# A graph layer's last stage: edge and self weights read from PSUM, and moments, roots and scales made for two steps at a time

## The diff under test

- The edge and self weights are written without the "+ 1", transposed to [partition, tile, head], into the same buffers' memory (`edge_w` in `hE`, `self_w` in `hD`). Two tensor_scalars go.
- The two multiplies of a step (weighting, self term) become scalar_tensor_tensor: (weight + 1) * row. For the first two steps the weight is read from SBUF, from step 2 on from PSUM bank 1, which VectorE fills ahead of steps 2, 18 and 34 with the weights of 16 steps (two copies, and a wait for them).
- From step 2 on, moments, the norm's root and the scales are made once for two steps (v even and v+1), with tiles of eight columns in place of four. Moments are made in even steps, scales in odd ones. `finish` moves from step v-2 to step v-3 and `store_late` from v-3 to v-4.

```diff
-SOFT_W = 31
+SOFT_W = 30
+        edge_w, self_w = [buf.rearrange("p h t -> p (h t)").rearrange("p (t h) -> p t h", h=H) for buf in (hE, hD)]
...
+        def batch(v):
+            return v if v < 2 else 1 + v // 2
+        def steps_of(b):
+            return range(b, b + 1) if b < 2 else range(2 * b - 2, min(2 * b, NV))
+        def halves_of(b):
+            return slice(steps_of(b)[0] % 2, steps_of(b)[-1] % 2 + 1)
+        W_FROM, W_STEPS = 2, 16
+        w_near = bank[:, 1, :].rearrange("p (k c) -> p k c", k=2)
+        def w_cols(k, v):
+            if v < W_FROM:
+                return (edge_w, self_w)[k][:, v * ST:(v + 1) * ST, :].rearrange("p j (h u) -> p (j h) u", u=1)
+            a = (v - W_FROM) % W_STEPS * ST * H
+            return w_near[:, k, a:a + ST * H].rearrange("p (g u) -> p g u", u=1)
...
-                if v >= 3:
-                    store_late(v - 3)
+                if v >= 4:
+                    store_late(v - 4)
...
-            def root(v, s):
-                act.wait_ge(mv_made, v + 1)
+            def root(b):
+                k = halves_of(b)
+                act.wait_ge(mv_made, b + 1)
...
             def finish(v):
-                act.wait_ge(norm_ready, v + 1)
+                act.wait_ge(norm_ready, batch(v) + 1)
...
-                if v > 3:
-                    finish(v - 2)
+                if v >= 5:
+                    finish(v - 3)
...
-                    root(v, v)
-                elif v > 2:
-                    root(v - 1, v - 1)
+                    root(v)
+                elif v >= 4 and v % 2 == 0:
+                    root(batch(v - 1))
...
-            soft(v_.tensor_tensor(heads(hE), heads(hB), heads(hA), ALU.mult))
-            soft(v_.tensor_scalar(heads(hE), heads(hE), 1.0, None, ALU.add))
+            soft(v_.tensor_tensor(edge_w.rearrange("p t h -> p h t"), heads(hB), heads(hA), ALU.mult))
...
-            soft(v_.tensor_tensor(heads(hC), heads(hC), heads(hA), ALU.mult))
-            soft(v_.tensor_scalar(heads(hC), heads(hC), 1.0, None, ALU.add))
+            soft(v_.tensor_tensor(self_w.rearrange("p t h -> p h t"), heads(hC), heads(hA), ALU.mult))
...
+            def bring_weights(c):
+                t0 = (W_FROM + c * W_STEPS) * ST
+                n = min(W_STEPS * ST, T - t0)
+                for k, kept in enumerate((edge_w, self_w)):
+                    last = v_.tensor_copy(w_near[:, k, 0:n * H], kept[:, t0:t0 + n, :].rearrange("p t h -> p (t h)"))
+                last.then_inc(w_brought, 1)
+                dve.wait_ge(w_brought, c + 1)
...
-                v_.tensor_tensor(r, r, w, ALU.mult).then_inc(weighted, 1)
+                if v >= W_FROM and (v - W_FROM) % W_STEPS == 0:
+                    bring_weights((v - W_FROM) // W_STEPS)
+                w = w_cols(0, v).to_broadcast([P, ST * H, HD])
+                v_.scalar_tensor_tensor(r, w, 1.0, r, ALU.add, ALU.mult).then_inc(weighted, 1)
...
+                w = w_cols(1, v).to_broadcast([P, ST * H, HD])
+                v_.scalar_tensor_tensor(self_term[:, k, :].rearrange("p (g c) -> p g c", c=HD), w, 1.0, hd, ALU.add, ALU.mult
+                                        ).then_inc(parts_made, 1)
...
-                atleast(dve, norm_ready, v - 1)
+                if v >= 2:
+                    dve.wait_ge(mv_made, batch(v - 2) + 1)
...
-                if v > 3:
-                    scales(v - 2, s + 2)
+                if v >= 5 and v % 2 == 1:
+                    scales(batch(v - 2))
...
-                moments_of(v - 1, s + 3)
+                if v % 2 == 0:
+                    moments_of(batch(v - 1))
```

More of the change, by code:

```diff
@@ L555, in _ @@
             store_sums(NV - 1)
-            for v in range(NV - 3, NV):
+            for v in range(NV - 4, NV):
                 store_late(v)
@@ L1115, in step_d @@
                 if v < 2:
-                    root(v, v)
-                elif v > 2:
-                    root(v - 1, v - 1)
+                    root(v)
+                elif v >= 4 and v % 2 == 0:
+                    root(batch(v - 1))
             act.wait_ge(c4_made, NV)
             over_d_steps(step_d)
+            finish(NV - 3)
             finish(NV - 2)
-            root(NV - 1, NV - 1)
+            root(batch(NV - 1))
             finish(NV - 1)
@@ L1639, in first_weights @@
             def first_weights():
-                soft(v_.tensor_tensor(heads(hB), heads(hC), bc(first_end), ALU.mult))
+                soft(v_.tensor_tensor(heads(hB), self_w.rearrange("p t h -> p h t"), bc(first_end), ALU.mult))
                 first_step(v_.tensor_reduce(first_w[:, :], heads(hB), AX.X, ALU.add))
-            def weight(v):
-                r = rows[:, bass.ds(v * ST, ST), :].rearrange("p j (h c) -> p j h c", c=HD)
-                w = hE[:, :, bass.ds(v * ST, ST)].rearrange("p h (j u) -> p j h u", u=1).to_broadcast([P, ST, H, HD])
-                v_.tensor_tensor(r, r, w, ALU.mult).then_inc(weighted, 1)
+            def bring_weights(c):
[5 more added lines that the diff above has]
+                dve.wait_ge(w_brought, c + 1)
+            def weight(v):
+                r = rows[:, bass.ds(v * ST, ST), :].rearrange("p j (h c) -> p (j h) c", c=HD)
+                if v >= W_FROM and (v - W_FROM) % W_STEPS == 0:
+                    bring_weights((v - W_FROM) // W_STEPS)
+                w = w_cols(0, v).to_broadcast([P, ST * H, HD])
+                v_.scalar_tensor_tensor(r, w, 1.0, r, ALU.add, ALU.mult).then_inc(weighted, 1)
             def edge_sum(v, j):
@@ L1663, in self_part @@
                 dve.wait_ge(h_loaded[v % 4], 16 * (v // 4 + 1))
[L1664 to L1667, removed]
+                hd = h_buf(v).rearrange("p (g c) -> p g c", c=HD)
+                w = w_cols(1, v).to_broadcast([P, ST * H, HD])
+                v_.scalar_tensor_tensor(self_term[:, k, :].rearrange("p (g c) -> p g c", c=HD), w, 1.0, hd, ALU.add, ALU.mult
+                                        ).then_inc(parts_made, 1)
             def norms(v, s):
@@ L1677, in norms, with moments_of, scales @@
                 last.then_inc(stats_made, 1)
-            def moments_of(v, s):
-                k = s % 2
-                dve.wait_ge(stats_made, v + 1)
+            def moments_of(b):
+                k = halves_of(b)
+                dve.wait_ge(stats_made, steps_of(b)[-1] + 1)
                 v_.tensor_tensor(mv[:, k, :, 0], bn6[:, k, :, 1], bn6[:, k, :, 4], ALU.add)
[L1684 to L1689, removed]
+                v_.tensor_tensor(cv_sum[:, k, :], bn6[:, k, :, 2], bn6[:, k, :, 5], ALU.add)
+                v_.tensor_tensor(m_diff[:, k, :], bn6[:, k, :, 1], bn6[:, k, :, 4], ALU.subtract).then_inc(diff_made, 1)
+                dve.wait_ge(diff_made, b + 1)
+                v_.scalar_tensor_tensor(m_sq[:, k, :], m_diff[:, k, :], 0.25, m_diff[:, k, :], ALU.mult, ALU.mult
+                                        ).then_inc(m_sq_made, 1)
+                dve.wait_ge(m_sq_made, b + 1)
+                v_.scalar_tensor_tensor(mv[:, k, :, 1], cv_sum[:, k, :], 1.0 / D, m_sq[:, k, :], ALU.mult, ALU.add
                                         ).then_inc(mv_made, 1)
[L1692 to L1697, removed]
+            def scales(b):
+                k = halves_of(b)
+                dve.wait_ge(root_o_done, b + 1)
+                atleast(dve, fin_made, steps_of(b)[0])
                 v_.reciprocal(rstd[:, k, :], root_o[:, k, :]).then_inc(rstd_made, 1)
-                dve.wait_ge(rstd_made, v + 1)
+                dve.wait_ge(rstd_made, b + 1)
                 v_.scalar_tensor_tensor(shift[:, k, :], mv[:, k, :, 0], -0.5, rstd[:, k, :], ALU.mult, ALU.mult
@@ L1708, in step_d @@
                     if v > 0:
-                        scales(v - 1, v - 1)
+                        scales(v - 1)
                     self_part(v, s)
@@ L1715, in step_d @@
                         norms(v, v)
-                        moments_of(v, v)
+                        moments_of(v)
                     if done is not None:
@@ L1736, in _ @@
             over_d_steps(step_d)
-            scales(NV - 2, NV - 2)
+            scales(batch(NV - 2))
             norms(NV - 1, NV - 1)
-            moments_of(NV - 1, NV - 1)
-            scales(NV - 1, NV - 1)
+            moments_of(batch(NV - 1))
+            scales(batch(NV - 1))
             first_weights()
             dve.wait_ge(first_h_landed, 16)
-            v_.tensor_tensor(first_self.rearrange("p (h c) -> p h c", c=HD), first_h.rearrange("p (h c) -> p h c", c=HD),
-                             first_w[:, :].rearrange("p (h u) -> p h u", u=1).to_broadcast([P, H, HD]), ALU.mult
-                             ).then_inc(first_self_made, 1)
+            v_.scalar_tensor_tensor(first_self.rearrange("p (h c) -> p h c", c=HD),
+                                    first_w[:, :].rearrange("p (h u) -> p h u", u=1).to_broadcast([P, H, HD]), 1.0,
+                                    first_h.rearrange("p (h c) -> p h c", c=HD), ALU.add, ALU.mult).then_inc(first_self_made, 1)
```

8 lines of the change are left out of this document (4 added, 4 removed).

## What the kernel has to compute

```python
edge_index = jnp.stack([src, dst])
x = _layernorm(x + _L0_gnn_ref(x, edge_index, ...))     # messages, segment sum, update
x = _layernorm(x + _L1_gnn_ref(x, edge_index, ...))     # attention with 4 heads

# the second layer, self loops included:
h = (x @ W.T).reshape(n, H, HD)
alpha = leaky_relu(a_src[src] + a_dst[dst], 0.2)
e = exp(alpha - segment_max(alpha, dst)[dst])
e = e / segment_sum(e, dst)[dst]
msg = h[src] * (e[:, :, None] + 1.0)
out = segment_sum(msg, dst)
```

## Baseline

| | |
|---|---|
| median of 3 runs | 1295.21 us |
| profiled execution, its own time | 1294.92 us |
| its span | 1293.2 us |
| mean granted TensorE clock | 0.951 |
| busy share of the span: PE, PEld | 86%, 69% |
| DVE, ACT, POOL | 79%, 65%, 64% |
| stage D, first weighting to last edge sum | 948.9 to 1228.9 us |

### Profiler output for the unedited kernel

The page is one execution under the profiler, slowest core; times in us unless marked ns, Lnnn a source line. Parts: engine busy times, 40 slices in busy tenths (PEclk is TensorE's granted clock), DMA queues, the critical chain, the costliest instruction groups (busy, mean ns, idle before and its releaser), DMA issues.

```text
span 1293.2 us, 25675 instructions
## 1 busy us (share of the span) xinstructions
PE 1106.1 (86%) x6652; PEld 896.7 (69%) x6760; DVE 1016.3 (79%) x4022; ACT 840.3 (65%) x3439; POOL 821.5 (64%) x836
## 2 busy tenths in 40 slices
PE   2999999999999999999589999999269999999910
PEld 2888888888888888888478787778135555555500
DVE  5667777778888888888588999898788888888820
ACT  0666665566777777777377888788337777777710
POOL 5766666666565655560557767676017777777776
PEclk9999999999999999999699999999679999999955
DMA  3677777765777777675566666665228888888631
GB/s 86 179 222 215 210 217 207 213 210 172 235 238 236 231 236 234 227 239 191 160 189 209 190 205 206 200 200 179 94 91 273 273 261 266 266 264 271 197 106 40
DMA packets 161092, 263.16 MB, mean 203 GB/s; under 512 B 31293, under 2 KB 50155, under 8 KB 160947
## 3 DMA queue, kind: packets, MB, share of 16 engines
q1 hardware_dynamic: 131250, 222.47, 52.5%
q0 software_dynamic: 29696, 39.05, 12.2%
HBM read 143.79 MB, written 130.26 MB: 212 GB/s over the span
## 4 chain that ended last, share of the span: by engine, by line
PE 31%; DVE 23%; POOL 19%; issue 13%; ACT 12%; DMA 1%; SPq 0%; DVEq 0%; ACTq 0%; POOLq 0%
POOL out L664 16%; PE bank L735 10%; ACT squares L965 5%; ACT squares_e L965 4%; DVE rows L1497 3%; PE bank L761 3%; PE bank L762 3%; DVE delta L1386 3%; PE bank L741 3%; DVE bank L1320 3%; PE bank L720 2%; POOL out L673 2%; PE bank L732 2%; DVE y_e L1394 2%; DVE out_st L1270 2%
## 5 line engine op out<-in xcount | busy, mean ns | idle before, releaser
L735 PE MATMUL bank<-w_yz,x_t 128*128 128x256 f32 x1568 | 406.8, 382 | 7.1 <-DVE out_st L1270 2.2
L965 ACT ACTIVATE squares<-bank 128x256 bf16<-128x256 f32 (+1 forms) x784 | 292.6, 380 | 100.1 <-PE bank L735 99.3
L735 PEld LDWEIGHTS bank<-w_yz,x_t 128*128 128x128 f32 x1568 | 300.2, 191 | 56.4 <-issue 0.8
L664 POOL DMA_INDIRECT out<-rows,dst_inner x196 | 217.7, 1111 | 110.8 <-issue 65.9
L634 POOL DMA_INDIRECT ring<-y_rows,q_i x196 | 197.0, 1005 | 117.0 <-DMA ring<-src_rows 60.7
L593 POOL DMA_INDIRECT ring<-in_x,heads_all x196 | 187.0, 954 | 119.9 <-PE bank L741 74.9
L593 POOL DMA_INDIRECT ring<-in_x,src_i x196 | 185.3, 946 | 89.7 <-issue 53.4
L1270 DVE TENSOR_TENSOR out_st<-bank,s_z 128x256 f32<-128x256 f32 x392 | 166.2, 424 | 13.4
L1265 DVE RECIPROCAL s_z<-root_z 128x2 f32<-128x2 f32 x392 | 63.4, 162 | 123.1 <-ACT root_z L980 122.1
L965 ACT ACTIVATION_READ_ACCUMULATOR squares<-bank 128x1 f32 (+1 forms) x784 | 158.1, 202 | 0.0
L732 PE MATMUL bank<-bias_yz,ones_b 128*128 128x512 bf16 (+1 forms) x311 | 118.9, 382 | 16.7 <-DVE out_st L1270 16.6
(11 more groups left out here) (285 smaller groups left out, 2299.8 us busy)
## 6 DMA issues: line engine op xcount, KB each, us to landing
x_in<-in_x SPq DMA_DIRECT2D x195, 256.0 KB
out<-out_st SPq DMA_DIRECT2D x195, 256.0 KB
src_rows<-delta SPq DMA_DIRECT2D x49, 256.0 KB, 4.0
y_rows<-y_e SPq DMA_DIRECT2D x49, 256.0 KB
node_rows<-node SPq DMA_DIRECT2D x49, 256.0 KB, 3.4
h_rows<-delta SPq DMA_DIRECT2D x49, 256.0 KB
ring<-src_rows SPq DMA_DIRECT2D x49, 256.0 KB, 4.3
ring<-node_rows SPq DMA_DIRECT2D x49, 256.0 KB, 3.9
```

Source lines behind the costliest of these rows:

```text
L664: pool.indirect_dma_start(out[:, :], bass.IndirectOffsetOnAxis(ap=dst_inner[0:EARLY, t:t + 1], axis=0), rows[0:EARLY, t, :], None, bounds_ ...
L735: mm = pe.matmul(bank[0:parts, b, j * 256:j * 256 + 256], x_t[:, k % 2, r:r + parts], w_yz[:, :], start=False, stop=True, skip_group_check ...
L965: return nc.scalar.activation(squares_to, in_, ACT.Square, scale=float(D) ** -0.5, accum_out=out1)
```

## Timing with the edit

The kernel now needs 0.97% less time.

| | before | after |
|---|---|---|
| median, us | 1295.39 (1294.89 to 1296.59, 4 runs) | 1283.36 (1280.39 to 1284.72, 4 runs) |
| ratio | | 0.9903, 95% interval 0.9884 to 0.9921 |
| profiled execution: time, span | 1294.92, 1293.2 | 1284.72, 1283.0 |

The change is faster by 12 us, and the forecast of 1283.4 holds. The profiled execution is the slowest of the four: it stands 1.6 above the 1283.1 that the sum gave for it. That the median meets the forecast to 0.04 us is luck: the four runs spread over 4.3 us.

The account below looks back on a forecast made before the run. A VectorE-ScalarE ring of 5.76 us a step was taken as the bound, GpSimd held to it. GpSimd's last step-48 scatter ending at 1238.7 instead of 1250.52, tail unchanged, gave -11.8 us: 1283.4, range 1277 to 1290.

Parts of the forecast that it names:

- the sum: Whole kernel: start, steps, chunks and GpSimd's end add to -11.8 us, profiled execution 1283.1, median 1283.4.
- Ring and pairs: Last stage: paired moments, roots and scales make odd steps 5.65 us and even 5.09, 5.37 a step.
- the ring: VectorE and ScalarE loop in the last stage (shift, finish, squares, roots, s_z, output, weight, edge sum), setting 5.76 us a step.
- The bank's part: Multiplies with PSUM weights take 0.69 us; long scatters become 0.99, so GpSimd needs 5.19 a step and gains on its trailing.
- The start: Before the steps: dropping two "+1" operations saves 1.2 us; strided product writes taken as nothing, upper end +1.6.
- GpSimd's end: Step 44's scatters start at 1209.1, trailing by 2.3; 21 operations of 1.30 and a 2.93 gap end at 1238.7.
- hang on VectorE's end, which moves by 16, so they stay covered: End of the last stage: the late loads move 16 us with VectorE's end and stay covered.
- The tail: Behind GpSimd's last step-48 scatter: 28 late scatters at 1.30 and the drain, 42.7 us before and after.
- GpSimd keeps 5.76 a step: Rival: long scatters are not VectorE's doing, GpSimd starts step 2 later; +4.7, 1299.9 us; chance 0.06.
- The PSUM operand is dear: Rival: from 0.84 us a multiply no gain; at half rate (1.22) the time is 1323; chance 0.05.
- The even step wins nothing: Rival: ScalarE or TensorE arrives late in even steps; +12.3, 1295.7 us, no change; chance 0.05.
- Half of it through DMA: Rival: DMA busy rises from 0.82 to 0.88, loads may come late now and then; 1287 to 1292; chance 0.08.

Follow-up runs that it names:

- the third experiment: The changed kernel with every step's weights read from SBUF and no copies to the PSUM bank: 1288.72 us, ratio 0.9952.
- W_FROM = NV: Setting that reads all weights from SBUF: changed kernel 1288.72 us; with late loads held 1284.79; with scales earlier and late loads held 1283.70.
- the ninth: The changed kernel with scales made at the even step's end, late loads held back and all weights read from SBUF: 1283.70 us, ratio 0.9898.
- the hold: SyncE's late loads wait until GpSimd has issued step 46's scatters; on the changed kernel 1282.36 us, ratio 0.9901; also added to other kernels.

## Looking back

### Why the prediction was right

*Ring and pairs.* This part was right. Odd steps were put at 5.65 and even ones at 5.09, and measure 5.60 and 5.07, with the wait at s_z in the odd ones alone. That the ring was the bound, and not GpSimd, is shown by the pairs alone (0.9959) against the bank alone (0.9999).

*The bank's part.* The operand costs nothing (681 to 684 ns, 0.69 taken), and the scatters fall to 0.99 as forecast. The same instructions with the weight in SBUF take 682 to 684 ns in the third experiment. So the dearer PSUM access that the Trainium skill gives ("VectorE: DVE Perf Modes", section on the TRN2 errata), an estimated 65 ns a multiply by its figures, isn't seen here. What the Trainium skill says of contention ("SBUF — State Buffer", "Who interferes with whom"), that two SBUF inputs contend with a GpSimd instruction that reads SBUF and one doesn't, the kernels with and without `W_FROM = NV` bear out, 0.99 against 1.02 to 1.47. The remark that the same section of the Trainium skill infers, that tensor_tensor would not hold up descriptor making, doesn't hold in the kernel before. What the bank is worth was right in kind: GpSimd can win back its lag. Without pairs that is nothing after the copies are paid, with them 2.4 us with the loads held and 5.4 without.

*The sum.* Two terms were mis-sized, and that they cancel by step 47 is luck. The start gained nothing: the 1.2 us of the two "+1" came back as 1.15 of strided writes (1547 and 1557 ns for two products of 974). Zero was taken, by the multiply L1648, and the upper end of 1.6 was the better guide. The first edge sum of step 5 is at 978.42 instead of 977.4: those 1.15, and 0.44 by which the first product began later in this execution (946.07 against 945.63), less 0.5 that steps 0 to 4 won beyond the forecast. The pace of 5.335 instead of 5.37 wins that back: step 47 starts at 1204.66 where 1204.65 was forecast, step 48 at 1210.27 where 1210.3 was. A chunk's step is 0.75 to 0.8 longer, where 0.85 was taken.

*GpSimd's end.* Step 44's scatters start at 1208.77 (1209.1 forecast, -0.3). The first gap was 5.09 where 3.96 was kept, and the lag drained to 1.9 all the same, where 2.3 was taken. Then two things were missed. The 784-element multiply for the first row (L1664) also reads the strided weights now, takes 1.54 instead of 0.97, and holds up a scatter: +0.7. And the gap of 2.93 was kept as it was, but is 4.17: +1.2. Together -0.3, +0.7 and +1.2 are the 1.6 by which the last scatter's end, 1240.3, misses 1238.7. The step that failed here is the sentence that the late loads "hang on VectorE's end, which moves by 16, so they stay covered": they are covered, but they moved by 15.4 us while GpSimd's gap began only 11.5 earlier (1222.16 against 1233.62), and so came to lie on top of that gap.

*The tail.* 42.7 us from the last L688 to the end of the span, as forecast.

*Why the median agrees better than the profiled execution* isn't settled: the other three runs of the changed kernel were 1.0 to 4.3 us shorter than it, and they have no trace.

*Rivals.* "GpSimd keeps 5.76 a step" falls with the scatters' mean of 1000 ns. "The PSUM operand is dear" falls with 681 ns. "The even step wins nothing" falls with its 5.07. "Half of it through DMA": the DMA engines rose to 0.89, even above the 0.88 assumed, but between 960 and 1210 us the only wait that the profile puts down to a DMA is one of 0.6 us. What did cost time is the late loads at GpSimd's gap.

### What to carry to other kernels

An engine that waits for nothing but issues exactly one round per step of another may be held by that other's instructions; look whether its long operations start inside them before calling it the bound, and then price the fix with the ring that remains: the same fix, its copies paid, was worth 0, 2.4 or about 4 us here, as the pace of that ring went from 5.76 to 5.335 and 5.17. When a stage gets shorter, list the transfers that are triggered by its end and ask what they land on now. A layout that saves an instruction has to be priced at every reader and writer of the array, also those outside the loop.

### What the runs showed of the hardware

- A GpSimd scatter that starts 0.055 us or more behind the start of a VectorE multiply with two SBUF inputs lasts until that multiply's end plus about 0.86 us (0.99 less 0.13). In the five kernels with all weights in SBUF this holds to 0.02 us for 225 of 225 such scatters that had more than 0.16 us of the multiply left: 1.04 and 1.14 with the multiplies of 0.68 above. With one of 1.54 that had 1.14 left it is 1.97 (2.00 by this).
- The one that starts first goes on. The 22 scatters of these kernels that started just before the multiply (up to 0.12 us) or up to 0.030 us behind its start took 0.99; in the ninth the multiply then takes up to 0.753 instead of 0.68, and ends 0.72 us behind the scatter's start.
- With one of the two inputs in PSUM neither waits: in the changed kernel 37 scatters start more than 0.05 us inside such a multiply with more than 0.16 us of it left, and take 0.98 to 1.00.
- A 32-bit stride of four elements on one operand of a 784-element VectorE multiply takes 1537 to 1557 ns instead of 974, written or read. The broadcast multiplies, which read each strided element 32 times, don't show it (0.68 in the earlier trace rows).
- GpSimd's gap in front of scatter 186 is 2.93 us with no large load issued close ahead of it (2.93 or 2.94 in every kernel with the hold, and before and with PSUM weights alone, where the loads went out behind it), and 4.17, 6.31, 6.69 and 7.27 in kernels where the late loads went out just ahead of it or in it. What GpSimd fetches or waits for in the gap, no record shows.
